# A fused decoder layer on one core: the context's sum of squares moved to a TensorE matmul, layer norm sums moved to the residual sums and a ScalarE square, and new orders of the steps

**Profiler page.** How to read it: one execution, slowest core, us unless ns; L and a number is a source line. 1 busy time by engine, 2 the same in 40 slices (tenths; PEclk the granted TensorE clock), 3 DMA queues, 4 the chain that set the end, 5 groups by cost and what they waited for, 6 DMA issues and landing times.

```text
span 3336.3 us, 65140 instructions
## 1 busy us (share of the span) xinstructions
PE 2684.7 (80%) x18960; PEld 1211.4 (36%) x18960; DVE 2375.6 (71%) x3533; ACT 1902.2 (57%) x2689; POOL 1571.8 (47%) x2328
## 2 busy tenths in 40 slices
PE   1578888888988898888889888888888898888763
PEld 1443333333433343333334333433333343334210
DVE  5266778777877777787778777877877787777662
ACT  0235566556656665566566556655665565666552
POOL 1333455445545554554455445545544554555323
PEclk9788899899999999899899999998999998999876
DMA  2233444344434433443334344434434443444211
GB/s 73 56 85 74 87 87 100 83 91 89 99 80 93 90 96 80 90 94 87 87 87 99 83 92 87 96 79 92 94 83 93 84 99 79 93 90 88 71 51 29
DMA packets 552554, 282.71 MB, mean 85 GB/s; under 512 B 411296, under 2 KB 501536, under 8 KB 552480
## 3 DMA queue, kind: packets, MB, share of 16 engines
q1 hardware_dynamic: 552480, 281.79, 37.9%
HBM read 112.28 MB, written 85.49 MB: 59 GB/s over the span
## 4 chain that ended last, share of the span: by engine, by line
PE 56%; DMA 20%; DVE 8%; ACT 7%; issue 6%; POOL 1%; SPq 1%; ACTq 0%; DVEq 0%; POOLq 0%
PE bank L930 21%; DMA xb<-x 16%; PE pv L1055 11%; PE st L1042 6%; PE mx L1028 6%; PE bank L1064 4%; ACT pp L612 3%; PE bank L923 2%; DVE nm L772 2%; PE bank L979 2%; ACT x L671 2%; DMA ctx_squares<-css 1%; PE bank L997 1%; DVE x L853 1%; ACT qkn L642 1%
## 5 line engine op out<-in xcount | busy, mean ns | idle before, releaser
L612 ACT ACTIVATE pp<-st,esc 128x1024 f32<-128x1024 f32 x1024 | 1138.2, 1112 | 580.5 <-PE st L1042 575.4
L772 DVE TENSOR_REDUCE nm<-mx 128x2 f32<-128x1024 f32 x1024 | 1245.6, 1216 | 186.2 <-PE mx L1028 184.8
L1055 PE MATMUL pv<-pp,vT 128*32 128x512 f32 x4096 | 592.6, 664 | 2.6 <-ACT pp L612 2.1
L1042 PE MATMUL st<-qp,kp 50*128 50x512 f16 x2048 | 403.9, 391 | 60.0 <-ACT pp L612 54.0
L1028 PE MATMUL mx<-kp,qp 48*128 48x512 f16 x2048 | 411.3, 398 | 38.1 <-DVE nm L772 36.9
L923 PE MATMUL bank<-ident,xb 128*128 128x128 f32 x256 | 70.7, 431 | 372.6 <-DMA xb<-x 371.0
L815 DVE TENSOR_TENSOR xT_l<-bank,xT_h 128x512 fp32r<-128x512 f32 x64 | 44.3, 692 | 455.3 <-ACT xT_h L629 455.3
L930 PE MATMUL bank<-w_h,xT_h 128*128 128x512 f32 x768 | 356.8, 465 | 5.6 <-DVE xT_l L815 5.5
L624 ACT ACTIVATE junkt<-csb 128x128 bf16<-128x128 f32 x64 | 19.8, 309 | 541.7 <-DMA csb<-ctx_squares 541.7
L930 PE MATMUL bank<-w_l,xT_h 128*128 128x512 f32 x768 | 309.0, 402 | 0.0
L930 PE MATMUL bank<-w_h,xT_l 128*128 128x512 f32 x768 | 308.3, 401 | 0.0
(11 more groups left out here) (133 smaller groups left out, 4969.8 us busy)
## 6 DMA issues: line engine op xcount, KB each, us to landing
qp<-q_rows SPq DMA_DIRECT2D x256, 96.0 KB, 2.2
kp<-k_rows SPq DMA_DIRECT2D x256, 96.0 KB, 2.1
xb<-x SPq DMA_DIRECT2D x64, 256.0 KB, 8.9
x_rows<-x SPq DMA_DIRECT2D x64, 256.0 KB, 2.3
cx<-ctx SPq DMA_DIRECT2D x64, 256.0 KB, 2.7
q_rows<-qpl SPq DMA_DIRECT2D x64, 256.0 KB, 2.7
k_rows<-kpl SPq DMA_DIRECT2D x64, 256.0 KB, 2.1
x<-x_rows SPq DMA_DIRECT2D x64, 256.0 KB, 2.6
```

The lines of the kernel that those rows point to most:

```text
L612: a.activation(pp[:, unit % 2, 2 * l:2 * (l + 1), :], st[:], ACT.Exp, scale=esc[b.i][:])\
L772: v.tensor_reduce(cols, mx[:], AX.X, ALU.max, negate=True).then_inc(mx_free, 1)
L1042: last = t.matmul(st[:, q, :], kp[b.i][rows, p, i * P:(i + 1) * P], qp[b.i][rows, p, :], start=True, stop=True)
L1055: last = t.matmul(pv[32 * j:32 * j + 2 * XD, :], vT[b.i][:, i, GROUPS * j + g, :], pp[:, unit % 2, j, :], start=(i == 0), stop=(i == KC - 1))
```

**Old kernel.**

| what | value |
|---|---|
| median of 3 executions | 3334.19 us (3327.47 to 3339.59) |
| profiled execution: time / span | 3338.01 / 3336.3 us |
| granted TensorE clock, whole span / 400 to 2900 us | 0.905 / 0.92 |
| busy, share of span: TensorE, VectorE, ScalarE, GpSimd | 80%, 71%, 57%, 47% |
| busy in one slot of 48.5 us (1495 to 1543.5 us): TensorE, VectorE, ScalarE, GpSimd | 41.13, 36.59, 29.76, 24.84 us |
| from issue to landing, median: `xb<-x`, `cx<-ctx` | 8.9, 2.7 us |
| from issue to landing, median: the store of `css`, the load of `csb` | 8.5, 3.9 us |
| from issue to landing, median: transposing loads of `qs`, `ks`, `xdT` | 4.3, 4.7, 3.1 us |

**Task.**

```python
x = layernorm(x + self_attn(x, Wqkv, q_norm_w, k_norm_w, Wo))  # 16 heads of 32, rms norm of q and k, rope, causal
x = layernorm(x + cross_attn(x, ctx, ctx))   # 8 heads, each of 16 of the 128 token rows; no weights
x = layernorm(x + ffn(x, weight))            # x and weight quantised to fp8 per 128 elements and back; one 512x512 linear

def _layernorm(x, axis=-1, eps=1e-05):
    m = jnp.mean(x, axis=axis, keepdims=True)
    v = jnp.var(x, axis=axis, keepdims=True)
    return (x - m) / jnp.sqrt(v + eps)

def cross_attn(q, k, v):  # q, k, v are [64, 128, 512]; the softmax runs over the 512 columns of k
    qh, kh, vh = q.reshape(512, 16, 512), k.reshape(512, 16, 512), v.reshape(512, 16, 512)
    sm = softmax(einsum('bdm,bdn->bmn', qh, kh) / sqrt(16))
    return einsum('bmn,bcn->bcm', sm, vh).reshape(64, 128, 512)
```

**Change tried.** The round trip of the context's row sums through DRAM goes (one store, one broadcast load, one ScalarE pass, two GpSimd operations). In its place TensorE multiplies a 128 x 128 matrix of ones with the column of row sums (`ctx_sum`), in a turn of a shared bank, and VectorE makes the power of two from the bits of the sum. `bn_stats` and `bn_aggr` of the three layer norms go: the residual sum gives the row total as a by-product (`accum_out`), GpSimd makes the negated mean of it (`layer_mean`), ScalarE squares the deviations with their sum (`layer_devs`). The orders of all five engines, the stages of many steps and the banks of three users are new.

```diff
--- before.py
+++ after.py
...
     TINY = 1e-30
+    CTX_TOP = float(2 * ONE_BITS + 2 * CTX_BITS + ONE_BITS) / 2 * 2 ** 23
...
         SP_STEPS = steps("""
-            ld_kp:1@4 turn_parts:0@1 ld_cx:0@3 st_qpl:0@3 turn_parts:1@1 st_css:0@3 ld_x:0@0
-            ld_css:0@3 turn_xd:0@7 st_kpl:0@3 st_out:0@8 ld_qp:0@3 st_sh1:0@1 ld_kp:0@3 ld_sh1:0@1
-            ld_x2r:0@6 st_sh2:0@4 ld_sh2:0@4 ld_qp:1@3 st_x2:0@2""")
+            ld_cx:0@3 ld_qp:1@4 ld_kp:1@4 ld_x:0@0 turn_xd:0@7 ld_x2r:0@6 st_kpl:0@3 ld_qp:0@3
+            st_sh1:0@1 st_x2:0@2 st_out:0@7 ld_kp:0@3 ld_sh1:0@1 st_sh2:0@4 ld_sh2:0@4 turn_parts:0@0
+            turn_parts:1@0 st_qpl:0@2""")
         POOL_STEPS = steps("""
-            quant_round:0@7 quant_round:1@7 quant_round:2@7 layer_rstd:0@2 ctx_pow:0@3 xd_low:0@7
-            ctx_scale:0@3 context_low:0@3 cross_scale:1@6 mean_square:0@0 rope_sum:0@0 part_low:0@0
-            mean_square:1@0 layer_rstd:1@6 mask:0@1 mask:1@1 layer_rstd:2@7 rope_sum:1@0 mask:2@1
-            mask:3@1 cross_scale:0@5 query_low:0@2 part_low:1@0 oT_low:0@1 quant_unit:0@6""")
+            quant_unit:0@7 mask:1@2 rope_sum:1@1 mask:2@2 mask:3@2 part_low:1@1 query_low:0@3
+            cross_scale:0@6 oT_low:0@2 quant_round:0@7 quant_round:1@7 quant_round:2@7 xd_low:0@7
+            cross_scale:1@6 layer_mean:0@2 ctx_scale:0@3 context_low:0@3 layer_rstd:0@2
+            layer_mean:2@7 layer_rstd:2@7 mean_square:0@0 layer_mean:1@6 layer_rstd:1@6 rope_sum:0@0
+            mean_square:1@0 part_low:0@0 mask:0@1""")
         ACT_STEPS = steps("""
-            value:0@1 probs:0@5 self_probs:2@2 probs:1@5 self_probs:3@2 probs:2@5 layernorm:1@7
-            part_high:1@1 probs:3@5 oT_high:0@2 probs:4@5 context_out:0@4 ctx_square:0@3 probs:5@5
-            probs:6@5 probs:7@5 ctx_total:0@3 xd_high:0@7 xT_high:0@0 probs:8@5 context_high:0@3
-            probs:9@5 layernorm:0@2 layernorm:2@8 probs:10@5 square:0@0 probs:11@5 probs:12@5
-            probs:13@5 part_high:0@0 square:1@0 self_probs:0@1 probs:14@5 query_high:0@2
-            self_probs:1@1 probs:15@5""")
+            probs:7@6 square:0@1 layernorm:2@8 probs:8@6 layer_devs:1@7 probs:9@6 layernorm:1@7
+            probs:10@6 square:1@1 part_high:0@1 self_probs:0@2 probs:11@6 self_probs:1@2 value:0@1
+            probs:12@6 self_probs:2@2 query_high:0@3 probs:13@6 self_probs:3@2 part_high:1@1
+            probs:14@6 probs:15@6 oT_high:0@2 probs:0@5 context_out:0@4 probs:1@5 probs:2@5
+            ctx_square:0@3 xd_high:0@7 probs:3@5 context_high:0@3 xT_high:0@0 probs:4@5
+            layer_devs:0@2 probs:5@5 probs:6@5 layernorm:0@2 layer_devs:2@7""")
         DVE_STEPS = steps("""
-            self_norm:0@2 cross_max:6@4 quant_scale:0@7 cross_max:7@4 quant_magic:0@7 cross_max:8@4
-            add_self:0@2 cross_max:9@4 self_max:0@1 self_max:1@1 cross_max:10@4 xT_low:0@0
-            ctx_exp:0@3 self_max:2@1 cross_max:11@4 cross_turn:0@5 cross_max:12@4 self_max:3@1
-            cross_max:13@4 self_shift:0@1 cross_max:14@4 rope_terms:0@0 cross_max:15@4 add_ffn:0@7
-            cross_shift:0@4 cross_max:0@3 add_cross:0@6 cross_max:1@3 rope_terms:1@0 cross_max:2@3
-            cross_max:3@3 ctx_inv:0@3 cross_max:4@3 cross_turn:1@5 cross_max:5@3 self_recip:0@1""")
+            self_max:2@2 cross_max:11@5 add_ffn:0@8 self_max:3@2 self_shift:0@2 cross_max:12@5
+            add_cross:0@7 cross_max:13@5 rope_terms:0@1 cross_max:14@5 cross_turn:0@6 cross_max:15@5
+            ctx_inv:0@5 cross_shift:0@5 cross_max:0@4 quant_scale:0@7 rope_terms:1@1 cross_max:1@4
+            cross_max:2@4 quant_magic:0@7 cross_max:3@4 self_recip:0@2 self_norm:0@2 cross_max:4@4
+            cross_max:5@4 cross_turn:1@6 cross_max:6@4 add_self:0@2 cross_max:7@4 self_max:0@1
+            cross_max:8@4 ctx_exp:0@3 self_max:1@1 cross_max:9@4 xT_low:0@0 cross_max:10@4""")
         PE_STEPS = steps("""
-            proj_v:0@1 proj_v:1@1 self_scores_T:1@2 cross_scores_T:15@6 cross_scores:2@4 proj_v:2@1
-            proj_v:3@1 self_scores_T:2@2 cross_scores_T:0@5 cross_scores:3@4 self_pv:0@2 self_pv:1@2
-            cross_scores_T:1@5 cross_scores:4@4 cross_pv:7@6 self_scores_T:3@2 cross_scores_T:2@5
-            cross_scores:5@4 self_pv:2@2 self_pv:3@2 cross_pv:0@5 cross_scores_T:3@5 context_T:0@4
-            cross_scores:6@4 cross_scores_T:4@5 cross_pv:1@5 cross_scores:7@4 cross_scores_T:5@5
-            proj_o:0@2 proj_o:1@2 cross_scores:8@4 proj_o:2@2 proj_o:3@2 cross_scores_T:6@5
-            cross_pv:2@5 cross_scores:9@4 cross_scores_T:7@5 self_scores:0@1 self_scores:1@1
-            self_scores:2@1 cross_scores:10@4 cross_scores_T:8@5 x_T:0@0 self_scores:3@1 cross_pv:3@5
-            cross_scores:11@4 proj_q:0@0 proj_q:1@0 cross_scores_T:9@5 cross_scores:12@4 proj_q:2@0
-            proj_q:3@0 cross_scores_T:10@5 cross_scores:13@4 cross_pv:4@5 ffn:0@7 cross_scores:14@4
-            cross_scores_T:11@5 ffn:1@7 ffn:2@7 cross_scores:15@4 cross_scores_T:12@5 ffn:3@7
-            proj_k:0@0 proj_k:1@0 proj_k:2@0 cross_scores:0@3 cross_scores_T:13@5 proj_k:3@0
-            self_scores_T:0@1 cross_pv:5@5 cross_pv:6@5 cross_scores:1@3 cross_scores_T:14@5""")
+            cross_scores:15@5 proj_k:3@1 proj_v:1@1 cross_scores:0@4 cross_scores_T:11@6
+            self_scores_T:0@2 proj_v:2@1 proj_v:3@1 self_scores_T:1@2 cross_pv:4@6
+            cross_scores_T:12@6 cross_scores:1@4 self_pv:0@2 self_scores_T:2@2 cross_scores_T:13@6
+            cross_scores:2@4 self_scores_T:3@2 self_pv:1@2 cross_pv:5@6 cross_scores:3@4
+            cross_scores_T:14@6 self_pv:2@2 self_pv:3@2 context_T:0@4 cross_scores_T:15@6
+            cross_pv:6@6 cross_scores:4@4 cross_scores_T:0@5 cross_pv:7@6 cross_scores:5@4
+            cross_scores_T:1@5 proj_o:0@2 proj_o:1@2 cross_scores_T:2@5 cross_scores:6@4 proj_o:2@2
+            proj_o:3@2 self_scores:0@1 cross_scores:7@4 cross_scores_T:3@5 cross_pv:0@5
+            self_scores:1@1 cross_scores:8@4 cross_pv:1@5 ctx_sum:0@3 x_T:0@0 cross_scores_T:4@5
+            cross_scores:9@4 self_scores:2@1 ffn:0@7 ffn:1@7 cross_scores:10@4 cross_scores_T:5@5
+            proj_q:0@0 ffn:2@7 cross_scores:11@4 cross_scores_T:6@5 ffn:3@7 self_scores:3@1
+            proj_q:1@0 cross_scores:12@4 cross_scores_T:7@5 proj_q:2@0 proj_q:3@0 proj_v:0@0
+            cross_scores:13@4 cross_scores_T:8@5 cross_pv:2@5 cross_pv:3@5 proj_k:0@0
+            cross_scores:14@4 cross_scores_T:9@5 proj_k:1@0 proj_k:2@0 cross_scores_T:10@5""")
 
         BANK = {
-            "xT": 2, "q": 2, "k": 1, "v": 0, "s1m0": 2, "s1m1": 0, "s1m2": 1, "s1m3": 0, "s1t0": 2,
-            "s1t1": 2, "s1t2": 1, "s1t3": 1, "pvo": 2, "pvs": 0, "wo": 1, "vT": 0, "ffn": 0}
+            "xT": 2, "q": 2, "k": 1, "v": 0, "s1m0": 1, "s1m1": 0, "s1m2": 1, "s1m3": 1, "s1t0": 2,
+            "s1t1": 2, "s1t2": 1, "s1t3": 1, "pvo": 2, "pvs": 0, "wo": 0, "vT": 1, "ffn": 0, "ct": 1}
         OPENS = {("x_T", 0): "xT", ("proj_q", 0): "q", ("proj_k", 0): "k", ("proj_v", 0): "v",
-                 ("self_pv", 0): "pvo", ("proj_o", 0): "wo", ("context_T", 0): "vT", ("ffn", 0): "ffn"}
+                 ("self_pv", 0): "pvo", ("proj_o", 0): "wo", ("context_T", 0): "vT", ("ffn", 0): "ffn",
+                 ("ctx_sum", 0): "ct"}
         OPENS.update({(name, k): f"{turn}{k}" for name, turn, n in (
...
-            def st_css(b, _):
-                sp.wait_ge(s_css, b.n(1, 1))
-                sp.sem_inc(passed_sp, 1)
-                sp.dma_start(css_d[b.idx()], css[:]).then_inc(d_css_stored, 16)
-
-            def ld_css(b, _):
-                sp.wait_ge(d_css_stored, b.n(16, 16))
-                sp.sem_inc(passed_sp, 1)
-                sp.wait_ge(s_ctot, b.n(1, 0))
-                sp.sem_inc(passed_sp, 1)
-                sp.dma_start(csb[:], css_d[b.idx()].rearrange("p a -> (p a)").partition_broadcast(P)).then_inc(d_css, 16)
...
+            def layer_mean(b, i):
+                if i == 1:
+                    pool.wait_ge(s_sum3, b.n(1, 1))
+                else:
+                    pool.wait_ge(*freed(("wo", None, "ffn")[i], b))
+                pool.sem_inc(passed_pool, 1)
+                g_.tensor_scalar(neg_mean[i][:], total[i][:], -1.0 / D, 0.0, ALU.mult, ALU.add).then_inc(s_nm[i], 1)
+
             def layer_rstd(b, i):
-                pool.wait_ge(s_mv[i], b.n(1, 1))
+                pool.wait_ge(s_devs[i], b.n(1, 1))
                 pool.sem_inc(passed_pool, 1)
-                g_.tensor_scalar(rstd[i][:], mv[i][:, 1:2], 1.0, LN_EPS, ALU.mult, ALU.add).then_inc(s_ve[i], 1)
+                g_.tensor_scalar(rstd[i][:], devs[i][:], 1.0 / D, LN_EPS, ALU.mult, ALU.add).then_inc(s_ve[i], 1)
                 pool.wait_ge(s_ve[i], b.n(1, 1))
                 g_.tensor_tensor(rstd[i][:], rstd[i][:], half[:], ALU.pow).then_inc(s_rstd[i], 1)
                 pool.wait_ge(s_rstd[i], b.n(1, 1))
-                pool.sem_inc(passed_pool, 1)
```

(89 more changed lines are left out.)

**Forecast.** The prediction took TensorE as pace setter, its 371.0 us wait for x closing a loop through residual sum, buffer and load. 3334 - 339 (wait) - 60 (clock) + 20 (ones matmul) + 80 (new waits) = 3035 us, range 2900 to 3210.

**Effect.** The edit saved 16.1% of the run time.

The changed kernel takes 2794.48 us (median, 2790.84 to 2806.54) against 3334.55 us for the kernel before measured beside it. The ratio is 0.8386, with a 95% interval of 0.8369 to 0.8404: 540 us less.

What follows compares the result with a forecast made beforehand.

Steps and rivals of the forecast that it cites:

- What bounds the kernel: TensorE, busy 80% of the span, sets the pace; its largest wait is for the tile of x, 371.0 us.
- Why the load of x was slow: Load of x takes 8.9 us against 2.7 us for the context tile, put down to the key parts' transposing load.
- The saved wait for x: TensorE's wait before the transpose of x: load lands in 3 to 5 us, saving 5.3 us per slot, 339 us.
- the 0.5 us a slot that the prediction left: TensorE's wait for x that stays, with about 4.7 us of TensorE work between output projection and transpose.
- The clock: TensorE is slow after the wait, 431 ns a transpose against 286; perhaps 1 us per slot returns, about 60 us.
- ones matmuls: The new one-column matmul costs TensorE a few tenths of a microsecond each time, some 20 us in all.
- New waits: About 80 us given back for TensorE's wait at the ones matmul and for meeting VectorE and ScalarE more often.
- the feared meeting of engines: A denser TensorE meets VectorE and ScalarE more often; part of the 80 us given back.
- The feared wait of TensorE for the row sums: The ones matmul, just before the transpose of x, waits for the context's load and square; part of the 80 us.
- The statistics are a side matter: Layer norm passes move from VectorE to ScalarE; neither binds, at 36.6 and 29.8 us of a 48.5 us slot.

**Why the time fell by 540 us and not by 300.**

The main cause of the measured outcome is the round trip of the context's row sums through DRAM. With its removal alone, all stages, nearly all orders and the layer norm statistics as before, the kernel took 2825.77 us, ratio 0.8481: 94% of the gain. What is costly in it is one store of 128 x 1 float32, 0.5 KB in pieces of 4 bytes. It takes 8.5 us, and the transfers issued behind it on the same queue while it is under way are late too: the load of x took 8.9 us before and 2.6 us after. Putting only this store back ahead of the load of x in the changed kernel gave 3382.41 us, 1.6% above the kernel before; a store of 64 KB in rows of 512 bytes in the same place gave 2808.27 us. Why a store in such pieces delays the transfers behind it, no run shows.

Two lines of the profile before bear on the points below: the other store of this form, among the DMA issues, and ScalarE's wait for the row sums' way back, among the groups of instructions:

```profile
ffn_max<-wmax SPq DMA_DIRECT2D x1, 0.5 KB, 7.5
```

```profile
L624 ACT ACTIVATE junkt<-csb 128x128 bf16<-128x128 f32 x64 | 19.8, 309 | 541.7 <-DMA csb<-ctx_squares 541.7
```

- **What bounds the kernel: half right.** The prediction read the wait for x, 371.0 us, as the pace setter, closed through the residual sum, the buffer and the load. That loop was there, and the wait fell to 4.7 us; but a second chain of about the same length ended in the same stall (third point).
- **Why the load of x was slow: wrong.** The prediction blamed the transposing load of the key parts, and named the tiny store between it and x only in passing. With the store gone and the transposing load left in place, x landed in 2.6 us; with the transposing load moved right ahead of x in the changed kernel, in 2.9 us. The profile before had the evidence: the store itself took 8.5 us, and the store of `ffn_max`, of the same 0.5 KB, took 7.5 us at the start, with no transposing load near. That the forecast held in direction was luck in this step: the change also removes the store, and that alone speeds up the load, whatever the new order of the transposing loads.
- **The second way through the round trip: not seen.** ScalarE's sum of the loaded row sums stands in its list ahead of the copy of the transposed x, and it waited 541.7 us for its load before. In four slots read from the trace of the kernel before, TensorE's query projection started only 0.1 to 0.7 us after the last copy of the transposed x, and in one of them the chain that ended last ran through the store (10.24 us) and its load back (3.83 us), not through x. With the load of x merely put ahead of the store in the old kernel, x landed in 2.7 us and the time still rose to 3510.24 us, since TensorE then waited 513.2 us at the query projection; the store was issued 2.5 us later there, which by an estimate of 64 x 2.5 = 162 us accounts for most of the rise. So a faster load of x alone would have brought some 0.1 to 0.7 us a slot, an estimate from these four slots; taking away the round trip removed both.
- **The saved wait for x: small miss.** The prediction took 5.3 us a slot, 339 us; measured are 371.0 - 4.7 = 366 us, 27 us more: with x landing in 2.6 us and not in 3 to 5, the 0.5 us a slot that the prediction left did not stay.
- **The clock: mechanism right, size less than half.** 60 us were forecast. TensorE's busy time fell from 2684.7 to 2575.2 us though it took on 24.4 us of ones matmuls (20 us forecast), so its old work is 134 us shorter. With the round trip alone removed it is 138 us shorter, so this is not the new orders' doing. The forecast took 1 us a slot from the 145 ns that each transpose of x lost. The transposes gave back only 70.7 - 42.0 = 28.7 us; the slow stretch, 4.2 us at a granted clock of 0.61 in the slot shown above, reached into the work behind them: the last product of the cross attention, which has a share right behind the transposes, fell from 592.6 to 545.4 us in all.
- **New waits: wrong sign, the largest miss.** 80 us were given back for a denser TensorE meeting the other engines. What is left of the 540 us after the terms above is 540 - 366 - 134 + 24 = 64 us saved: an error of 144 us. TensorE's wait for masked probabilities fell from 28.2 to 2.0 us, for exponentials from 54.0 to 35.5, for maxima from 36.9 to 27.8. With the round trip alone removed they were 28.1, 34.6 and 41.1 us: the exponentials' part came with the stall, the rest only with the new orders and statistics, and the 4.2 us more for the maxima are all that shows of the feared meeting of engines. The feared wait of TensorE for the row sums, just ahead of the transpose of x, does not show: ahead of the ones matmul it idled for 0.3 us in the whole execution. Together the misses make 27 + 74 + 144 - 4 = 241 us, the distance from 3035 to 2794 us.
- **"The statistics are a side matter": wrong once the stall is gone.** VectorE did not bind in a slot of 48.27 us. With the statistics put back on VectorE in the changed kernel the time was 2884.86 us, 90 us more: three passes of 0.695 us and three of 0.182 are 2.6 us of VectorE a slot, VectorE was busy 90% of the time, TensorE's wait for the maxima that VectorE makes rose from 27.8 to 111.1 us, and the slot grew by 1.5 us, to 41.11 us.

The parts do not add up. With bn_stats and the matmul of ones, the old orders took 2826 us and the new orders 2885 us; the new orders with the new statistics took 2794 us. So the new orders cost about 2% with the old statistics and pay only with the new ones. The new statistics in the old orders were not tried, so the last 31 us are not divided between the two.

**What to carry to other kernels.**

Rank the DMA issues by landing time against size: a 0.5 KB transfer that takes 8.5 us is a fault to be followed, and so is a 256 KB load that takes 8.9 us where its twin takes 2.7 us; look at everything issued ahead of it on the queue, the smallest first. When all engines stand still in one stretch of a slot, several chains may end there together, and shortening one of them brings little; ask of each in-order list what stands ahead of the step that is needed next. An engine called non-binding in a stalled slot has to be judged again at the length that the slot will have.

**What the runs showed of the hardware.**

- A store of one float32 from each of 128 partitions took 7.2 to 10.2 us (medians of the kernels that have it), and one of 128 float32 from each, 64 KB, 1.6 us. Ahead of 256 KB and of a transposing load the narrow one stretched these from 2.6 to 9.8 us and from 3.1 to 9.5 us; a load of x issued 0.6 us ahead of it landed in 2.7 us. The Trainium skill (DMA: Bandwidth & Descriptors, Specifications) gives 512 B as the smallest transfer for line rate and says that below it the engine does a read-modify-write. The 4-byte store agrees in direction. But the store of the self shifts (8 KB, 64 bytes from each partition) took 1.7 us in the kernel before and that of the cross shifts (16 KB, 128 bytes from each) 1.5 us, both in rows far below 512 bytes, so most of the cost lies below 64 bytes a row, and that bound alone does not tell which small store is slow. Whether a read-modify-write is the cause no run here shows, and none varied the width of one and the same store between 4 and 512 bytes.
- Small transfers are not slow as such: besides these stores, loads of 4 KB took 1.9 us.
- A transposing load right ahead of a plain load on the same queue did not delay it: issued 3.1 us behind the start of one that took 4.4 us, the load of x took 2.9 us (median), and 2.6 us where none was near.
